# Second attention: weight sums in four products of 256 columns, output bias in one product, gates summed in blocks of four, four value buffers in the last steps

### What is the reference?

```python
def cope(query, attn_logits, pos_emb):
    gates = sigmoid(attn_logits)
    pos = cumsum(gates[..., ::-1], axis=-1)[..., ::-1]
    pos = minimum(pos, 124)
    ...                      # interpolation of query . pos_emb between floor(pos) and ceil(pos)
attn_logits = einsum('hbsd,hbtd->hbst', q, k) / sqrt(8)
attn = softmax(attn_logits + cope(q, attn_logits, pos_emb), axis=-1)
out = einsum('hbst,hbtd->hbsd', attn, v) @ Wo + bo
```

### What was edited?

The sums of weights over 16 keys, 16 products of 64 columns, become four products of 256 columns that leave four partial sums, which VectorE adds before it takes the reciprocal. The output bias is added by one product of 512 columns ahead of the four output products, and before the wait for the mixture. The reversed cumulative sum over 16 keys goes in three additions inside blocks of four keys and three from block to block. From step 11 on, the weighted values of the four queries have four buffers. The wait that v_step has before the fourth query's values, for the second mixing, stays.

```diff
@@ -1188,7 +1188,9 @@
 
 
 INNER_AT = 22
-HALVED = ()
+SUMMED_BY = 4
+CUM = 4
+LAST_EXPERT_STEP = 10
 
 
 def group_of(keys):
@@ -1288,7 +1290,9 @@
         hidden2 = sb("hidden2", [P, 4, N])
 
         spare = hidden2[:, :, :].rearrange("p k n -> p (k n)").rearrange("p (t c) -> p t c", c=D)
-        weighted = [spare, prod[:, :, :], spare, spare]
+        by_key = lambda x: x.rearrange("p k n -> p (k n)").rearrange("p (t c) -> p t c", c=D)
+        two_buffers = [spare, prod[:, :, :], spare, spare]
+        four_buffers = [spare, prod[:, :, :], by_key(m.hidden[:, :, :]), by_key(m.xe[:, :, :])]
         kterms = [kterm[:, :, :, :].rearrange("p t g h -> p (t g h)")]
         kterms += [prod[:, :, :].rearrange("p t c -> p (t c)")[:, n * S * G * H:(n + 1) * S * G * H] for n in range(2)]
         z_t = o_t
@@ -1299,6 +1303,10 @@
 
         def row(g):
             return lambda j: t.x[:, G * g + j, :]
+
+        def weighted(i):
+
+            return four_buffers if i > LAST_EXPERT_STEP else two_buffers
 
         def keys_of(g):
 
@@ -1346,9 +1354,10 @@
         def pe_weight_sums(pe, i):
             pe.wait_ge(s_p, i)
             pe.wait_ge(s_q_read, min(i + 1, GROUPS))
-            for k in range(S):
-                mm = pe.matmul(w_bank[:, 0:G * H], t.ident[:, :], acc[:, k, :, :].rearrange("p g h -> p (g h)"),
-                               start=(k == 0), stop=(k == S - 1))
+            for k in range(0, S, SUMMED_BY):
+                mm = pe.matmul(w_bank[:, 0:SUMMED_BY * G * H], t.ident[:, :],
+                               acc[:, k:k + SUMMED_BY, :, :].rearrange("p t g h -> p (t g h)"),
+                               start=(k == 0), stop=(k == S - SUMMED_BY))
             mm.then_inc(s_wsum, 1)
 
         def pe_mix(pe, i, j):
@@ -1356,18 +1365,19 @@
             if j == 0:
                 pe.wait_ge(s_y2_read, i)
             pe.wait_ge(s_vprod, 4 * (i - 1) + j + 1)
-            keys = S // 2 if j in HALVED else S
-            for k in range(keys):
-                mm = pe.matmul(y2_bank[:, j * P:(j + 1) * P], weighted[j][:, k, :], t.ident[:, :],
-                               start=(k == 0), stop=(k == keys - 1), is_transpose=True)
+            for k in range(S):
+                mm = pe.matmul(y2_bank[:, j * P:(j + 1) * P], weighted(i)[j][:, k, :], t.ident[:, :],
+                               start=(k == 0), stop=(k == S - 1), is_transpose=True)
             mm.then_inc(s_vsum, 1)
 
         def pe_project(pe, i, n2):
             pe.wait_ge(s_m2_read, n2 + 2)
+            pe.matmul(m2[:, :].rearrange("p (g d) -> p g d", g=G), m.ones_row[:, :],
+                      t.b_o[0:1, :].unsqueeze(1).broadcast_to([1, G, D]), start=True, stop=False, skip_group_check=True)
             pe.wait_ge(s_mixed, i)
             for j in range(G):
-                pe.matmul(m2[:, j * P:(j + 1) * P], o_t[:, j * P:(j + 1) * P], t.w_o[:, :], start=True, stop=False)
-                mm = pe.matmul(m2[:, j * P:(j + 1) * P], m.ones_row[:, :], t.b_o[0:1, :], start=False, stop=True)
+                mm = pe.matmul(m2[:, j * P:(j + 1) * P], o_t[:, j * P:(j + 1) * P], t.w_o[:, :],
+                               start=False, stop=(j == G - 1), skip_group_check=True)
             mm.then_inc(s_m2, 1)
 
         def pe_turn_last(pe, i, n2):
@@ -1474,9 +1484,13 @@
 
 
             dve.wait_ge(s_tanh, 2 * i + 2)
-            flat = pos[:, :, :, :].rearrange("p t g h -> p t (g h)")
-            for k in range(S - 2, -1, -1):
-                own(dve.tensor_tensor(flat[:, k, :], flat[:, k, :], flat[:, k + 1, :], ALU.add))
+            blocks = pos[:, :, :, :].rearrange("p (b k) g h -> p b k (g h)", k=CUM)
+            for k in range(CUM - 2, -1, -1):
+                own(dve.tensor_tensor(blocks[:, :, k, :], blocks[:, :, k, :], blocks[:, :, k + 1, :], ALU.add))
+                dve.wait_ge(s_vec_m, own.value())
+            for b in range(S // CUM - 2, -1, -1):
+                own(dve.tensor_tensor(blocks[:, b, :, :], blocks[:, b, :, :],
+                                      blocks[:, b + 1, 0, :].unsqueeze(1).broadcast_to([P, CUM, G * H]), ALU.add))
                 dve.wait_ge(s_vec_m, own.value())
             dve.wait_ge(s_k_read, 4 * i + 5)
             own(dve.scalar_tensor_tensor(acc[:, :, :, :].rearrange("p t g h -> p (t g h)"),
@@ -1513,8 +1527,11 @@
 
         def v_weight_sums(dve, own, i):
             dve.wait_ge(s_wsum, i)
-            dve.reciprocal(wsum[:, :], w_bank[:, 0:G * H]).then_inc(s_wsum_read, 1)
+            dve.tensor_reduce(wsum[:, :], w_bank[:, 0:SUMMED_BY * G * H].rearrange("p (t n) -> p n t", t=SUMMED_BY),
+                              AX.X, ALU.add).then_inc(s_wsum_read, 1)
             dve.wait_ge(s_wsum_read, i)
+            own(dve.reciprocal(wsum[:, :], wsum[:, :]))
+            dve.wait_ge(s_vec_q, own.value())
             flat = acc[:, :, :, :].rearrange("p t g h -> p t (g h)")
             own(dve.tensor_tensor(flat, flat, wsum[:, :].unsqueeze(1).broadcast_to([P, S, G * H]), ALU.mult))
             dve.wait_ge(s_vec_q, own.value())
@@ -1523,15 +1540,12 @@
 
             values = keys_of(i - 1)[:, :, D:2 * D].rearrange("p t (h d) -> p t h d", d=HD)
             weights = acc[:, :, j, :].unsqueeze(3).broadcast_to([P, S, H, HD])
-            if j != 1:
+            if i > LAST_EXPERT_STEP and j != 1:
+                dve.wait_ge(s_vsum, 4 * (i - 1) + 1)
+            elif j != 1:
                 dve.wait_ge(s_vsum, 4 * (i - 1) + (1, None, 2, 4)[j])
-            ins = dve.tensor_tensor(weighted[j].rearrange("p t (h d) -> p t h d", d=HD), weights, values, ALU.mult)
-            if j in HALVED:
-                own(ins)
-                dve.wait_ge(s_vec_q, own.value())
-                ins = dve.tensor_tensor(weighted[j][:, 0:S // 2, :], weighted[j][:, 0:S // 2, :],
-                                        weighted[j][:, S // 2:S, :], ALU.add)
-            ins.then_inc(s_vprod, 1)
+            dve.tensor_tensor(weighted(i)[j].rearrange("p t (h d) -> p t h d", d=HD), weights, values, ALU.mult)\
+               .then_inc(s_vprod, 1)
 
         def v_stats2(dve, own, i, number, rows):
             v_stats(dve, own, rows, stats2, mv2, s_var2, s_rstd2, 3 * (i - 1) + number)
```

### What does the profiler show before the change?

How to read it: one execution, slowest core, us unless ns; L and a number is a source line. 1 busy time by engine, 2 the same in 40 slices (tenths; PEclk the granted TensorE clock), 3 DMA queues, 4 the chain that set the end, 5 groups by cost and what they waited for, 6 DMA issues and landing times. The chain is left out here.

```text
span 2595.4 us, 38914 instructions
## 1 busy us (share of the span) xinstructions
PE 2135.1 (82%) x13077; PEld 1337.0 (52%) x13077; DVE 1763.0 (68%) x4741; ACT 1108.6 (43%) x1845; POOL 784.7 (30%) x1366
## 2 busy tenths in 40 slices
PE   3688999999999999879798988998998985645545
PEld 1133555555555555556566756766666654433333
DVE  3777666666666666112877878679758878888882
ACT  0345555555555555434244444444534342222222
POOL 3234444444444443222113332323233122011110
PEclk9999999999999999979898999899988986666666
DMA  5434322332323320000000010010001000000000
GB/s 132 119 69 105 71 67 67 67 67 67 67 67 67 67 67 19 1 35 32 33 17 21 5 37 34 5 38 3 36 5 37 1 5 5 4 5 5 0 4 8
DMA packets 87817, 101.27 MB, mean 39 GB/s; under 512 B 11065, under 2 KB 82369, under 8 KB 83521
## 3 DMA queue, kind: packets, MB, share of 16 engines
q1 hardware_dynamic: 80770, 94.42, 14.8%
q10 hardware_dynamic: 6848, 4.36, 0.6%
HBM read 68.35 MB, written 29.62 MB: 38 GB/s over the span
## 5 line engine op out<-in xcount | busy, mean ns | idle before, releaser
L783 DVE CUSTOM_DVE_ANT_0 scores<-scores,causal 128x512 f32<-128x512 f32 (+3 forms) x1024 | 474.9, 521 | 313.0 <-PE scores L643 311.7
L493 PEld LDWEIGHTS experts_bank<-w,hidden 128*128 128x128 f32 x4096 | 533.7, 196 | 191.5 <-issue 158.0
L493 PE MATMUL experts_bank<-w,hidden 128*128 128x128 f32 x4096 | 564.2, 282 | 11.3 <-ACT hidden L481 11.3
L898 ACT ACTIVATE probs<-turned 128x1024 f32<-128x1024 f32 x320 | 326.4, 1020 | 80.8 <-PE turned L663 53.8
L984 POOL TENSOR_SCALAR_AFFINE_SELECT probs<-probs 128x256 f32<-128x256 f32 (+1 forms) x448 | 191.2, 440 | 529.7 <-ACT probs L898 525.6
L481 ACT ACTIVATE hidden<-rest_bank 128x512 f32<-128x512 f32 x288 | 171.4, 597 | 414.4 <-issue 266.2
L475 PE MATMUL rest_bank<-xe,w 128*128 128x512 f32 x576 | 323.2, 649 | 27.6 <-POOL xe L464 17.7
L1721 POOL TENSOR_SCALAR shift<-mv2b 128x4 f32<-128x4 f32 x48 | 59.4, 1238 | 931.9 <-DVE mv2b L1451 931.9
L481 ACT ACTIVATE hidden<-hidden_bank 128x512 f32<-128x512 f32 x224 | 133.5, 596 | 297.3 <-PE hidden_bank L475 165.8
L475 PE MATMUL hidden_bank<-xe,w 128*128 128x512 f32 x448 | 231.7, 599 | 0.0
L464 POOL TENSOR_TENSOR xe<-xn_t,mask_all 128x512 f32<-128x512 f32 x128 | 175.4, 1377 | 85.9 <-PE rest_bank L475 33.2
(11 more groups left out here) (233 smaller groups left out, 3144.3 us busy)
## 6 DMA issues: line engine op xcount, KB each, us to landing
mask_all<-mask_scratch SPq DMA_DIRECT2D x32, 1024.0 KB, 5.2
stack_q<-parts_q SPq DMA_DIRECT2D x96, 128.0 KB, 2.5
stack_k<-parts_k SPq DMA_DIRECT2D x96, 128.0 KB, 2.4
q_stack<-stack_q SPq DMA_DIRECT2D x32, 384.0 KB, 6.0
k_stack<-stack_k SPq DMA_DIRECT2D x32, 384.0 KB, 9.5
x<-in_L_attn_batch_dram SPq DMA_DIRECT2D x16, 256.0 KB, 5.3
w<-in_L_ffn_W_dram ACTq DMA_DIRECT2D x16, 256.0 KB, 3.0
out_dram<-x SPq DMA_DIRECT2D x16, 256.0 KB, 2.3
```

The costliest lines, as they stand in the source:

```text
L493: mm = pe.matmul(bank[:, n * P:(n + 1) * P], m.hidden[:, q % 4, n * P:(n + 1) * P], t.w2[:, k, :], start=False, stop=(k == E * F - 1), ski ...
L783: ins = dve.tensor_tensor_reduce(scores, scores, t.causal[:, N - width:N], 1.0, LOWEST, ALU.add, ALU.max, mx[:, w % 2, e, p, qt:qt + 1])
L898: act.activation(dst, src, ACT.Exp, scale=SCALE).then_inc(s_exp, 1)
```

### What were the times without the change?

| what | us |
|---|---|
| median of 3 runs (lowest, highest) | 2603.51 (2603.06, 2611.86) |
| the profiled execution's own time | 2597.1 |
| its span in the trace | 2595.4 |
| busy in the span: TensorE, VectorE, ScalarE, GpSimd | 2135.1, 1763.0, 1108.6, 784.7 |
| 1400 to 1550: TensorE busy, VectorE busy, granted clock | 130.25, 117.36, 0.94 |
| 1850 to 2000: the same | 130.80, 115.36, 0.86 |
| 2000 to 2100: the same | 93.22, 71.52, 0.97 |
| 2300 to 2400: the same | 55.42, 85.49, 0.62 |
| one early step: output and bias products (L1369, L1370), start of the first to start of what follows | 1756.77 to 1759.99 |

### What did the forecast say?

VectorE was taken to limit the late steps, with TensorE answering it, and a nearly full TensorE the ten early ones, each gating the other. Gains of 33 us late and 25 early, 58 off 2603.5, gave 2545 us, range 2515 to 2575.

### Did it help?

Change in run time: -2.5%.

The changed kernel takes 2539.58 us (median of 4 runs, 2538.57 to 2545.08) against 2603.93 us for the kernel before; the ratio is 0.9752, with a 95% interval of 0.9735 to 0.9770. That is 64 us less. A second measurement gave 2540.31 against 2605.32 us, ratio 0.9747 (0.9731 to 0.9763).

What follows compares the result with a forecast made beforehand.

Steps and rivals of the forecast that it cites:

- The late steps' sum: Second attention's steps without expert products: weight sums, gates and value buffers together gain 5.9 us in each of three steps.
- the two others: Late steps of smaller gain: 4 us where the logits stand after the values, 3 where another chain ends last.
- The last: Last step of the second attention: gains some 7 us, since the shorter projection also counts there.
- The late weight sums: Late steps: sums take half of 7.09 us, VectorE's 2.61 us wait goes, added reduction costs about 0.5: 2.1 us gained.
- The gates: Late steps: 15 additions in 3.83 us become six of 0.42 us, 2.6 us: 1.1 us gained.
- The buffers: Late steps: fourth product, which waited 3.34 us for its buffer's reader, waits only for the second mixing: about 2.7 us gained.
- The early steps: Ten steps with TensorE nearly full of expert products: sums, bias and gates shorten, not adding up; 2.5 us each, 25 us.
- The rival: TensorE's clock granted 0.86 throughout: some 850 us grow by about 70, giving 2612 us; chance of any slower result 0.02.

### Why was the prediction right, and where it wasn't?

The prediction said 2545 us, from 33 us gained in the late steps and 25 in the ten early ones. Measured were 2539.6 us against 2603.9, and in the traces 35.5 us in the late steps, about 20 in the early ones and 3 in step 0, which had not been counted; 6 of the 64 us stand in no stretch.

**The main cause.** In the late steps (11 to the last, without expert work) VectorE waits far less for TensorE: 13.3 us in all for the weight sums and the value buffers, where it was 42.1. In the ten steps before, TensorE has less to do: 734 us, where it was 782. Late, undoing one part at a time cost 13.8 us (the value buffers), 9.7 (weight sums), 3.6 (gates) and 2.3 (bias): 29.4 of the 35.5 us. Early, undoing TensorE's two shorter pieces, weight sums and bias, together cost 23.6 us, all that had been gained there.

**The late steps' sum, 5.9 us in each of three steps: right.** Steps 13 to 15 became 5.8, 6.3 and 6.0 us shorter. Of the two others, counted with 4 and 3 us, step 12 gave 3.7 but step 11 7.7: VectorE's wait for the weight sums fell there from 5.75 to 2.45 us, and its two waits for the shared buffer, 1.03 and 2.93 us, went. The last, counted with some 7, gave 6.0.

**The late weight sums, 2.1 us in each of three steps: right.** VectorE's wait of 2.61 us vanished and the reduction cost 0.45 us, which leaves 2.16. With the sums undone these steps grew by 1.0 to 2.2 us.

**The gates, 3.83 us to about 2.6, 1.1 us in each late step: right as a duration** (2.65 us), and nearly as a gain: with the gates undone the late stretch, which holds five gate sums, was 4.9 us longer, 1.0 each. The last step has none and came 1.3 us shorter: VectorE's wait for the second mixing was 0.43 us there and 1.28 in the changed kernel, 6.1 and 7.5 us over steps 13 to 16. So part of the gates' saving ends in that wait, and 3.6 us are left.

**The buffers, 2.7 us a step, limited by the wait that stayed: right.** Undone they cost 13.8 us in five steps.

**The early steps: the step that was loose was what would count there.** The prediction counted the sums (3.68 us to 1.7 at the high clock, measured 1.89), the bias (1.5 us less, measured 1.2) and the gates (5.89 to 3.5, measured 2.65 in six of ten steps and 4.6 in the other four, 3.4 on average; but 5.89 was one step's, and with the old gates three of the ten take 3.85), said that TensorE and VectorE gate each other so that these don't add up, and put 2.5 us on a step, without a working. Measured were about 2.0 in the traces, so that it came near is partly luck. The gates hardly count in the traces: undone they cost 2.6 us in all ten steps (by the medians 10.9 us in the whole kernel, where the traces find 7.3), and with changed gates but TensorE's two pieces as before the early steps were no shorter than in the kernel before (885.2 against 881.5 us). By the medians of that kernel and of before, 26.6 us apart, 3 us could be left for them, since 22.5 of the 26.6 lie in the late steps and 1.1 in step 0. The prediction had not seen that undoing TensorE's two pieces one by one costs little (2.3 and 8.7 us) and undoing both much more (23.6; by the medians of the whole kernel 30.2 and 38.7). Nor had it the idle time that grew: TensorE lost 48 us of work and 21 us of time, its wait behind the weight sums, before an expert product, rose from 5.2 to 25.0 us, and the gap before the transposed rows from 57.6 to 68.9. With ScalarE's scaling of the inner network's result moved behind three expert items that first wait was gone, and the early steps were 5.5 us longer; TensorE's wait for VectorE's weighted values rose from 6.2 to 36.7 us. So the wait was a place where the slack shows, not the cause.

**The rival, an emptier TensorE that is granted less clock over the early steps (some 70 us more, 2612 us in all; with 70 on 2545 it would be 2615): did not come about on the whole.** The granted clock was 0.92 there after the change and 0.91 before, and the experts' products, the same in both, took 505 us and not 515. But it acts in single steps. Behind a wait of 3.58 us for ScalarE the next product of 512 columns took 1.80 us and the eight instructions behind it 1.92, at a granted clock of 0.55 from 1801.3 to 1804.8 us; behind the wait of 1.74 us in the same step, with the sums undone, the same pair took 1.13 and 1.05, at 1.00. So 1.2 GHz followed the longer wait here. The Trainium skill, "TensorE: Matmul & The Clock Gate", section "HAM oscillation — how this bites in real kernels", tells of waits (there for a DMA) after which TensorE starts slow again; these two waits agree with it. The early steps have seven such waits. In the two traces of the changed kernel they are 3.56 to 3.59 us long, and thirteen of the fourteen were followed by products that ran wholly or in part at the low clock; with the sums undone, where they are 1.73 to 2.02 us, one of seven was. With the sums undone the sums themselves take 22.8 us longer in the early steps and TensorE as a whole 18.6, so about 4 us were paid back. The length of the wait alone doesn't decide, though: in the changed kernel one wait of 3.58 us was followed by 1.12 and 1.05 us, and with sums and bias both undone three waits of 1.73 or 1.74 us by 1.80 to 2.08 and 1.72 to 1.92. How much of the early result is the clock and how much the order of waits stays open: no kernel here held the clock fixed.

### What carries over to other kernels?

Before counting a saving on an engine that is 90% busy, look for what releases it right behind the shortened piece: if that is another engine's chain with its own length, the saving can become idle time, as here 27 of 48 us. Undoing parts one at a time can understate parts that share one slack (early steps: 11.0 us for two, 23.6 for the pair; by whole medians 30.2 and 38.7), so undo the pair too before saying which part did it. Single traces differ by up to 12 us in work that no edit touched, so cut the span where the change begins and keep the medians beside the stretches. And where one wait of an engine is taken away and nothing is gained, read its next wait: 25.0 us before the expert products became 36.7 us, from 6, before the mixing.

### What did the runs show of the hardware?

**Instructions of 64 columns in f32 take as long as those of 128.** Counted from start to the start of what follows, at the high clock, 32 instructions of 64 columns took 3.52 us (1794.62 to 1798.14, 0.11 each), eight of 128 (L493) 0.89 us (1736.13 to 1737.02, 0.11 each), and eight of 256 took 1.73 (1795.04 to 1796.77, 0.22 each). That is why 16 products of 64 cost twice what four of 256 do. Each instruction of 64 comes with a weight load of 128 columns, which the trace of before shows at about 0.2 us each in the low clock (6.90 us for 32, beside 7.09 of products). The Trainium skill, "TensorE: Matmul & The Clock Gate", section "LDWEIGHTS (loading the stationary operand)", has the load depend on the columns of the stationary operand alone; that fits, but no run changed the load by itself.

**VectorE's additions are held, one at a time, beside GpSimd's two-input products.** Three gate additions of 256 columns took 1.31 to 1.34 us together in six early steps and 2.28 in four. In the four steps two of the three keep their 0.42 us and one takes 1.37 (ns min/median/max, in the step at 1594 and, for a quick one, in the step at 1761):

```profile
L1489 DVE TENSOR_TENSOR pos<-pos x3: 418/424/1371, 1594.0 to 1594.9; 128x256 f32<-128x256 f32 x3
```
```profile
L1489 DVE TENSOR_TENSOR pos<-pos x3: 392/424/424, 1761.1 to 1762.0; 128x256 f32<-128x256 f32 x3
```

In these four steps GpSimd multiplies the experts' rows at that time, two products of 1.4 to 1.5 us, and two of the six additions are held:

```profile
1594.53 2.89 POOL L464 TENSOR_TENSOR xe<-xn_t,mask_all 128x512 f32<-128x512 f32 x2
```

The kernel before has the same: of the 15 additions that took 5.89 us in the step at 1770 the median is 0.23 us and the longest 1.32, with GpSimd's two products beside them from 1773.07 on. So in a step where they meet, GpSimd's two products cost the gate sums about 2 us whether there are 15 additions (5.89 against 3.83) or six (4.57 against 2.65). The Trainium skill, "SBUF — State Buffer", section "Who interferes with whom", holds that a VectorE instruction with two inputs in SBUF contends with a GpSimd instruction that reads SBUF, over a port pair that is an exclusive lock; additions held for about one GpSimd product agree with it, and no run here took GpSimd's work away.
